# Decay ring in SBUF, in-place input products and a normalisation moved to ScalarE, in a state-space mixer

### What is the reference?

```python
xz = x @ in_proj_w.T
x_inner, z = jnp.split(xz, 2, axis=-1)
x_conv = _silu((x_c + conv_b[None, :, None]).transpose(0, 2, 1))      # x_c: depthwise convolution, 4 taps
x_dbl = x_conv @ x_proj_w.T
dt = jax.nn.softplus(dt_lr @ dt_proj_w.T + dt_proj_b)
dA = jnp.exp(jnp.einsum('bld,dn->bldn', dt, A))
dBx = jnp.einsum('bld,bln->bldn', dt * x_conv, B_ssm)
def step(h, inp):
    a_t, bx_t, c_t = inp
    h = a_t * h + bx_t
    y_t = jnp.einsum('bdn,bn->bd', h, c_t)
    return (h, y_t)
y = ys.transpose(1, 0, 2) + x_conv * D_param
return y * _silu(z) @ out_proj_w.T
...
x = _layernorm(x + mixer(x))        # (x - m) / sqrt(v + eps)
```

### What does the change do?

- `pa` becomes a ring of three tiles in SBUF; the exponential of step s waits for scan s - 3 instead of scan s - 1.
- `px` is gone. `pb` becomes a ring of two tiles in PSUM; `inputs` writes its product over `pb`, the scan reads it there, and `spread_b(s)` waits for scan s - 2 instead of product s - 1.
- GpSimd's eight softplus pieces for a sequence stood in steps 22 to 29 of the one before. Four now stand in steps 22, 24, 26, 28, and the four of the second channel block in steps 1, 3, 5, 7 of the sequence itself. The first sequence's pieces of the second block stood ahead of all its steps.
- The norm's last operation, (r - mean) * rstd on VectorE at step 10, becomes r * rstd - mean * rstd on ScalarE at step 15; GpSimd makes mean * rstd and ScalarE its negative.
- Side work of ScalarE and TensorE moves by one to three steps, and the gates of the first sequence come after its first steps.

```diff
+    FIRST, SECOND = (22, 24, 26, 28), (1, 3, 5, 7)
...
-    XT, PX, HS, HC, CS = 3, 3, 3, 3, 4
+    XT, PA, PB, HS, HC, CS = 3, 3, 2, 3, 3, 4
...
-        px = sb("m_px", [P, PX, CTX], F32)
+        pa = sb("m_pa", [P, PA, CTX], F32)
...
+        shift = sb("m_shift", [P, NT], F32)
+        nshift = sb("m_nshift", [P, NT], F32)
...
-        pa = ctx.enter_context(nc.psum_tensor("m_pa", [P, CTX], F32))
-        pb = ctx.enter_context(nc.psum_tensor("m_pb", [P, CTX], F32))
+        pb = ctx.enter_context(nc.psum_tensor("m_pb", [P, PB, CTX], F32))
...
+        shift_ok = sem("m_shift_ok")
...
-        wd_raw = px[:, 0, 0:NB * P]
+        wd_raw = pa[:, 0, 0:NB * P]
...
-                    if k == 12 and b > 0:
+                    if k == 14 and b > 0:
...
             def power(b):
...
+                pool.wait_ge(pow_done, 2 * b + 1)
+                pool.tensor_tensor(shift[:, :], mv[:, :, 0], rstd[:, :], ALU.mult).then_inc(pow_done, 1)
...
             def softplus(b, c, part):
...
-            for part in range(4):
-                softplus(0, 1, part)
...
-                    if b + 1 < BATCH and 22 <= k < 26:
-                        softplus(b + 1, 0, k - 22)
-                    if b + 1 < BATCH and 26 <= k < 30:
-                        softplus(b + 1, 1, k - 26)
+                    if b + 1 < BATCH and k in FIRST:
+                        softplus(b + 1, 0, FIRST.index(k))
+                    if k in SECOND:
+                        softplus(b, 1, SECOND.index(k))
...
         @block.scalar
...
-                if s:
-                    act.wait_ge(scan_done, s)
-                act.activation(pa[:, :], dt[:, b % 2, c, :], ACT.Exp, scale=av[:, c * NS + n:c * NS + n + 1]).then_inc(a_done, 1)
+                if s >= PA:
+                    act.wait_ge(scan_done, s - PA + 1)
+                act.activation(pa[:, s % PA, :], dt[:, b % 2, c, :], ACT.Exp, scale=av[:, c * NS + n:c * NS + n + 1]).then_inc(a_done, 1)
...
             def tokens_hi(b, half):
...
+            def normed(b):
+                act.wait_ge(pow_done, 2 * (b + 1))
+                act.activation(nshift[:, :], shift[:, :], ACT.Copy, scale=-1.0).then_inc(shift_ok, 1)
+                if b:
+                    act.wait_ge(z_out, 16 * HALVES * b)
+                act.wait_ge(shift_ok, b + 1)
+                for t in range(NT):
+                    m = act.activation(y3[:, t, :], r[:, t, :], ACT.Identity, bias=nshift[:, t:t + 1], scale=rstd[:, t:t + 1])
+                m.then_inc(y_ok, 1)
             def ahead(b, k):
-                if k in (1, 2):
-                    tokens_hi(b, k - 1)
-                elif k == 9:
+                if k in (2, 3):
+                    tokens_hi(b, k - 2)
+                elif k == 10:
...
-                elif k == 13:
+                elif k == 14:
...
-                elif k in (16, 17):
-                    projected(b, k - 16)
-                elif 20 <= k < 23:
-                    softplus(b, 0, k - 20)
-                elif 23 <= k < 26:
-                    softplus(b, 1, k - 23)
-                elif k == 27:
+                elif k in (17, 18):
+                    projected(b, k - 17)
+                elif 21 <= k < 24:
+                    softplus(b, 0, k - 21)
+                elif 26 <= k < 29:
+                    softplus(b, 1, k - 26)
+                elif k == 30:
...
-                elif k == 29:
+                elif k == 31:
...
-            for k in range(3):
+            for k in range(4):
...
-            for k in range(3, STEPS):
+            for k in range(4, 30):
...
+                    if b == 0 and k in (1, 2):
+                        ahead(0, 29 + k)
+                    if b > 0 and k == 15:
+                        normed(b - 1)
...
+            normed(BATCH - 1)
...
         @block.tensor
         def _(pe):
...
-                if s:
-                    pe.wait_ge(px_done, s)
+                if s >= PB:
+                    pe.wait_ge(scan_done, s - PB + 1)
...
-                    m = pe.matmul(pb[:, half_of(half)], sl[:, n * P:(n + 1) * P], xs[:, b % 2, half_of(half)], start=True, stop=True)
+                    m = pe.matmul(pb[:, s % PB, half_of(half)], sl[:, n * P:(n + 1) * P], xs[:, b % 2, half_of(half)], start=True, stop=True)
...
             def add_up(s):
...
-                elif k == 24:
+                elif k == 26:
...
-                elif k == 28:
+                elif k == 29:
...
-            for k in range(STEPS):
+            for k in range(26):
...
+            for k in range(26, STEPS):
+                ahead(0, k)
...
-            def normed(b):
-                dve.wait_ge(pow_done, b + 1)
-                if b:
-                    dve.wait_ge(z_out, 16 * HALVES * b)
-                for t in range(NT):
-                    m = dve.tensor_scalar(y3[:, t, :], r[:, t, :], mv[:, t, 0:1], rstd[:, t:t + 1], ALU.subtract, ALU.mult)
-                m.then_inc(y_ok, 1)
             def inputs(s):
...
-                if s >= PX:
-                    dve.wait_ge(scan_done, s - PX + 1)
-                dve.tensor_tensor(px[:, s % PX, :], pb[:, :], dtx[:, b % 2, c, :], ALU.mult).then_inc(px_done, 1)
+                dve.tensor_tensor(pb[:, s % PB, :], pb[:, s % PB, :], dtx[:, b % 2, c, :], ALU.mult).then_inc(px_done, 1)
...
             def scan(s):
...
-                dve.tensor_tensor_scan(hs[:, s % HS, :], pa[:, :], px[:, s % PX, :], 0.0, ALU.mult, ALU.add).then_inc(scan_done, 1)
+                dve.tensor_tensor_scan(hs[:, s % HS, :], pa[:, s % PA, :], pb[:, s % PB, :], 0.0, ALU.mult, ALU.add).then_inc(scan_done, 1)
...
             def softplus(b, c):
...
-                elif k == 10:
-                    normed(b)
...
-            normed(last)
...
 def ternary_ffn(nc, given, z_d, out):
...
```

### Where does the old version spend its time?

The page is one execution under the profiler, slowest core; times in us unless marked ns, Lnnn a source line. Parts: engine busy times, 40 slices in busy tenths (PEclk is TensorE's granted clock), DMA queues, the critical chain, the costliest instruction groups (busy, mean ns, idle before and its releaser), DMA issues. The chain is left out here.

```text
span 2160.0 us, 32210 instructions
## 1 busy us (share of the span) xinstructions
PE 1929.2 (89%) x10866; PEld 1146.3 (53%) x10866; DVE 1381.6 (64%) x1732; ACT 934.2 (43%) x1136; POOL 1289.4 (60%) x847
## 2 busy tenths in 40 slices
PE   6999999999999999999969999994787878886657
PEld 3555555555555555555547887872443434332347
DVE  5656666566665666666624444432788989899875
ACT  2454554554545545455433323224555463542231
POOL 2777777777777777777742222220668586685552
PEclk9999999999999999999988999997799999999975
DMA  2211010110111101101111121103233433433210
GB/s 91 98 45 44 29 44 34 44 44 29 44 38 40 44 29 44 47 31 44 54 47 63 49 97 49 53 5 128 88 137 127 142 122 127 146 131 134 98 59 30
DMA packets 49431, 148.36 MB, mean 69 GB/s; under 512 B 6305, under 2 KB 7329, under 8 KB 47969
## 3 DMA queue, kind: packets, MB, share of 16 engines
q1 hardware_dynamic: 49376, 147.68, 19.8%
HBM read 124.33 MB, written 23.33 MB: 68 GB/s over the span
## 5 line engine op out<-in xcount | busy, mean ns | idle before, releaser
L315 POOL TENSOR_TENSOR a_acc<-a_acc,a_e 128x1024 f32<-128x1024 f32 (+3 forms) x256 | 502.0, 1961 | 88.3 <-ACT a_e L373 76.3
L373 ACT ACTIVATE a_e<-a_ps 128x1024 f32<-128x1024 f32 (+3 forms) x384 | 345.9, 918 | 339.1 <-PE a_ps L489 184.6
L1307 POOL TENSOR_TENSOR m_hc<-m_hs,m_cs 128x1024 f32<-128x1024 f32 x128 | 302.8, 2369 | 155.3 <-DVE m_hs L1645 140.1
L504 PE MATMUL a_po<-a_e,a_v 128*64 128x512 f32 (+3 forms) x1536 | 334.6, 549 | 0.7 <-ACT a_e L373 0.5
L1645 DVE TENSOR_TENSOR_SCAN m_hs<-m_pa,m_px 128x1024 f32<-128x1024 f32 x128 | 292.9, 2288 | 32.6 <-issue 18.8
L315 POOL TENSOR_TENSOR a_acc<-a_e 128x1024 f32<-128x1024 f32 x64 | 153.2, 2394 | 226.4 <-ACT a_e L373 226.4
L575 DVE TENSOR_REDUCE a_part<-a_ps 128x2 f32<-128x1024 f32 (+3 forms) x256 | 252.2, 1017 | 55.0 <-PE a_ps L458 54.9
L1530 PE MATMUL m_py<-m_hc,m_idf 128*128 128x512 f32 x512 | 253.6, 620 | 6.4 <-POOL m_hc L1307 6.2
L1336 ACT ACTIVATE m_pa<-m_dt,m_av 128x1024 f32<-128x1024 f32 x128 | 143.2, 1119 | 263.8 <-DVE m_hs L1645 263.7
L1518 PE MATMUL m_pb<-m_xs,m_sl 128*128 128x512 f32 x256 | 100.7, 477 | 99.0 <-DVE m_px L1638 98.7
L504 PEld LDWEIGHTS a_po<-a_e,a_v 128*64 128x64 f32 x1536 | 95.8, 136 | 166.9 <-issue 109.8
(11 more groups left out here) (200 smaller groups left out, 3435.3 us busy)
## 6 DMA issues: line engine op xcount, KB each, us to landing
m_cs<-readout_rows SPq DMA_DIRECT2D x128, 512.0 KB, 3.7
a_xb<-in_xT SPq DMA_DIRECT2D x32, 512.0 KB, 4.1
attended<-a_ots SPq DMA_DIRECT2D x64, 256.0 KB, 2.0
f_ot<-attended SPq DMA_DIRECT2D x8, 2048.0 KB, 8.0
a_w<-in_wpk SPq DMA_DIRECT2D x32, 257.0 KB, 2.7
a_e<-in_xT SPq DMA_DIRECT2D x4, 512.0 KB, 7.9
f_xt<-in_x_tok SPq DMA_DIRECT2D x8, 256.0 KB, 7.9
f_raw<-in_w_hid SPq DMA_DIRECT2D x2, 1024.0 KB, 8.7
```

Of the source, the lines that this page charges most:

```text
L315: pool.tensor_tensor(acc[:, c, :, lo:BANK], before[:, :, lo:BANK], e[:, slot, :, lo:BANK], ALU.add).then_inc(add_done, 1)
L373: act.activation(e[:, slot, :, lo:BANK], ps[:, at, :, lo:BANK], ACT.Exp).then_inc(s_free, 1)
L504: m = pe.matmul(po[h * DK:(h + 1) * DK, lo:BANK], v[:, slot, j, h * DK:(h + 1) * DK], e[:, exp_no(0, c, j) % ESLOTS, h, lo:BANK], start=(j ...
L1307: pool.tensor_tensor(hc[:, s % HC, :], hs[:, s % HS, :], cs[:, s % CS, :], ALU.mult).then_inc(hc_done, 1)
```

### How long did it take before?

| | |
|---|---|
| median time, 3 runs | 2161.88 us (2161.58 to 2163.78) |
| profiled execution | 2161.82 us, its span 2160.0 us |
| mean granted TensorE clock | 0.954 |
| busy, whole span | PE 89%, DVE 64%, POOL 60%, ACT 43% |
| first and last scan start | 1526.3 and 2038.9 us |
| 1620 to 1650 us of the span (30 us) | PE 19.48, DVE 25.58, ACT 19.70, POOL 28.98 us busy |
| 1890 to 1920 us | PE 22.40, DVE 26.46, ACT 18.41, POOL 29.42 us busy |

### Did it help?

New time over old: 1.0392, so slower.

| | before | after |
|---|---|---|
| median time | 2161.58 us (2161.2 to 2163.78, 5 runs) | 2246.93 us (2245.45 to 2249.84, 5 runs) |
| ratio to before | | 1.0392, 95% interval 1.0378 to 1.0407 |
| span of the profiled execution | 2160.0 us | 2246.6 us |
| mean granted TensorE clock | 0.954 | 0.95 |
| first scan's start to the last one's | 512.7 us | 601.2 us |

The kernel is slower by 85.4 us, inside the predicted range of 2215 to 2320 us. All of it lies between the first and the last of the 128 scans (+88.6 us).

What follows compares the result with a forecast made beforehand. The prediction took VectorE, with a product and a scan in each of 128 steps, as the bound. Its terms, 139 + 9 - 19 - 15 - 9 + 1.5 = +106 us, led to 2266 us, range 2215 to 2320.

Steps and rivals of the forecast that it cites:

- The open round trip: Spreading B waits for scan s and product s+2 needs it: 1.1 us in each of 126 steps, +139 us.
- TensorE's side work: Sums and convolutions in TensorE's way when a scan ends: perhaps 9 us added.
- a lower clock throughout: TensorE, pausing in each step, may get the lower clock longer; a 1.39 us round trip throughout adds another 37 us.
- The decay ring is worth little: Scans ahead of the change waited only 1.2 us in all for the decay, so its ring frees little.
- The gains of 42 us: Savings set against the round trip: 19 us scan waits, 15 us norm, 9 us start, less 1.5 us last norm.
- the scans' waits without a named releaser: Scan waits where GpSimd is full of softplus pieces should go, pieces being spread and pitch longer: 18.8 us.
- the norm: Norm leaves VectorE: in three of four sequences 6.5 us of work and about 9 us of rstd waiting, -15 us.
- the start: The first product no longer waits 8.7 us for the gates' matmuls: -9 us.
- the end: The last norm, through GpSimd and ScalarE, adds some 1.5 us.

### Why was the prediction right in outcome, and where its terms were off?

**The open round trip: right, and the main cause.** The prediction said that spreading B for step s+2 now has to wait for scan s, while VectorE wants the product of step s+2 right behind that scan, so that each step holds a bare trip through TensorE. That is what made the kernel 85.4 us slower. The waits ahead of the product rose from 15.5 to 127.3 us. Running each product directly ahead of its own scan, with every tile and release left as in the changed kernel, took those waits to 4.2 us and the time from 2246.93 to 2129.17 us. The two medians come from different batches of runs; as ratios to the kernel before they are 1.0392 and 0.9834, so the open trip costs some 120 us and the change without it is 1.7%, or 36 us, faster than the kernel before.

**Its size: too large, 148 us for some 120.** The term was 1.1 us in 126 steps plus 9 us for TensorE's side work. Measured were 0.82 us in a regular step, which is the quick case that the prediction had worked out at 0.85 us, and 112 us more waiting in all, side work included. Side work was priced too low, not too high: of the waits' 23 us beyond 0.82 us each, some 4 are eight waits of 1.31 us in stretches at the lower clock, 4 are the gates' matmuls in the first sequence, and the rest is side work ahead of the spreading. The mean of 1.1 us made room for a TensorE that runs at the lower clock, and 37 us more were named for a lower clock throughout; but the mean granted clock stayed at 0.95 (0.954 before), and between 1550 and 2100 us no stretch of 50 us was under 0.90. The 1.39 us that the 37 us were worked out from stand in no row; the wait read at the lower clock was 1.31 us. Three of these windows of the kernel after, with their bounds, length, busy time of PE, PEld, DVE, ACT and POOL (and instructions), granted clock, DMA share and GB/s:

```profile
1550.00:1600.00 50.00, 39.24 (x120) 21.43 (x118) 37.96 (x24) 20.75 (x19) 31.85 (x14) 1.00 0.33 116
1600.00:1650.00 50.00, 34.11 (x77) 15.08 (x76) 37.16 (x24) 23.98 (x25) 28.02 (x13) 0.90 0.31 106
...
2050.00:2100.00 50.00, 30.35 (x72) 13.03 (x70) 39.07 (x25) 12.65 (x11) 26.28 (x12) 0.97 0.35 120
```

**"The decay ring is worth little": the step whose reasoning failed.** It was read from the waits: only 1.2 us of the scans' waits were put down to the exponential. But in the kernel before, the exponential starts when a scan ends and takes 1.12 us, and the product next to it takes 1.20 us and starts 0.1 us earlier; the exponential ends last, by 0.03 us, and with its signal holds the scan by some 0.2 us in every regular step. Computing half of each exponential took the regular step of the kernel before from 3.53 to 3.32 us. Most of the 18.8 us of scan waits without a named releaser were waits for the decay too: eight of these nine scans start 0.09 us after their exponential ends. In the longest, the exponential stood in ScalarE's queue behind two softplus instructions, the first of which had waited 3.69 us for GpSimd. The timeline of the kernel before, ScalarE and VectorE:

```profile
1617.50 1.11 ACT L1376 ACTIVATE m_ex<-m_pr,m_cv 128x1024 f32<-128x1024 f32 x1 [3.69 <-POOL m_tq L1291]
...
1619.51 1.12 ACT L1336 ACTIVATE m_pa<-m_dt,m_av 128x1024 f32<-128x1024 f32 x1
...
1620.71 2.29 DVE L1645 TENSOR_TENSOR_SCAN m_hs<-m_pa,m_px 128x1024 f32<-128x1024 f32 x1 [3.42 <-issue]
```

For the changed kernel the statement came out all the same, by luck: the open trip keeps the product back until long after the exponential, so the ring has no more to give. Cutting it to one tile left the regular step at 4.24 us and cost some 8 us in all. The changed kernel's step adds up as 0.82 us of waiting, plus 0.08 us because the product no longer starts under the scan's end, less 0.18 us because the scan starts 1.14 us after its neighbouring product's start and no longer 1.32: 0.72 us, and 0.71 us was measured (4.24 against 3.53 us).

**The gains of 42 us.** The prediction set 42 us against the trip: 19 for the scans' waits without a named releaser, 15 for the norm, 9 for the start, less 1.5 at the end. (Its terms add up to 2268 us, where it says 2266.) The softplus waits went nearly as forecast (some 17 us in three sequences), and so did the norm (its step fell from 8.44 to 4.24 us, three times). The start did not: the first scan came 4.4 us earlier, in spite of a stage that began 3.8 us later, but the next step took 8.27 us instead of 3.53, because the gates' matmuls now stand ahead of the third spreading of B. With the trip closed the rest of the change gave 36 us; part of that is the regular step itself (3.45 against 3.53 us), which no term of the prediction had. So the outcome is the difference of two terms that were both too large: 148 less 42 was forecast, some 120 less 36 was measured. And these gains are not independent of the rings. With both rings undone and all the rest kept, the kernel took 2161.46 us, 0.1% under the kernel before: the silu, table loads and gates on ScalarE then hold back the one decay tile, and the scan behind it, by 1.4 us and more at a time, and the first two steps alone cost 13 us more than before. From these two runs, 2161.46 and 2129.17 us, it seems that the moved side work pays only with a decay that runs ahead; no run has the one without the other in an otherwise equal kernel. How much the norm alone or the softplus pieces alone give was not tried.

**Why the products were moved at all.** The prediction did not ask why the products left SBUF, and it matters. With the decay in SBUF and the products in SBUF as well, the scan took 3.25 us instead of 2.28 in the mean, and the kernel 2282.28 us; the same with the decay ring as the only change, 2299.79 us. A scan with both inputs in SBUF waited for GpSimd's multiply to end and then took 2.15 us. So with the decay in SBUF the product should stand in PSUM, and the change puts it into the tiles of B. The PSUM tile that the decay left could also hold products of their own beside a single tile of B; that was not tried. The mistake in the change is not the place but that VectorE's order, made for tiles released by a product, was kept for tiles released by a scan.

### What carries over to other kernels?

When a buffer comes to be released later (by a scan instead of a product), walk through the order of each engine and ask whether its next instruction needs something that can only start now; if so, the trip to the other engine is paid in full in each step, and turning the order may be enough, as it was here. Waits that this profile names are only those long enough to show: where two engines end within 0.1 us of each other in each step, the one that is not named can be what sets the pitch. And before an operand of VectorE is moved to SBUF, look at where the other one lies and at what GpSimd reads at that time.

### What did the runs show of the hardware that was not expected?

- A scan of 128 x 1024 in fp32 with both inputs in SBUF, started while a GpSimd multiply on SBUF runs, ends 2.15 us after that multiply, up to 4.4 us after its own start; a GpSimd multiply started during such a scan ends some 2.16 us after the scan. With one input in PSUM the scan takes 2.28 us beside the same GpSimd work. The Trainium skill has the rule (page "SBUF — State Buffer", section "Who interferes with whom"), for two SBUF inputs in general.
- The trip from VectorE to TensorE (two matmuls of 512 columns, their operands declared fp32r in the kernel) and back is 0.82 us where the granted clock was 1.00 (2102 to 2108 us of the kernel after), and 1.31 us in the eight waits that fell into stretches at the lower clock (0.62 in the mean from 1766 to 1774 us). The product in place in PSUM takes 1.23 us, against 1.20 us from PSUM to SBUF.
